# Cross-attention on one core: single score banks, three row-maximum banks, value products in two blocks

**Profiler page.** One profiled execution on the slowest core, in us unless ns is written; L12 is line 12 of the kernel. 1 busy time (PEld: TensorE's weight loads), 2 busy tenths in 40 slices (PEclk: granted clock), 3 DMA queues, 4 the chain that ended last, 5 costly groups with the idle time before them and its releaser, 6 DMA issues. The chain is left out here.

```text
span 2805.0 us, 63430 instructions
## 1 busy us (share of the span) xinstructions
PE 2529.1 (90%) x19829; PEld 1775.4 (63%) x19829; DVE 2130.5 (76%) x4399; ACT 1657.8 (59%) x3296; POOL 691.1 (25%) x892
## 2 busy tenths in 40 slices
PE   5975899999999956999999999798999999999798
PEld 3652566666666534666666666495666666666698
DVE  4458788788788678787887888677788788788676
ACT  2420566666666523666666666524666666666687
POOL 2000332332332101323323322253232233232000
PEclk9979899999999957999999999798999999999899
DMA  5610332332332202322322322103233233231100
GB/s 154 211 55 0 88 75 61 77 74 59 78 74 48 53 3 46 75 71 67 74 68 69 74 67 71 39 0 78 54 84 74 53 84 74 53 74 33 70 1 13
DMA packets 69679, 180.42 MB, mean 64 GB/s; under 512 B 14233, under 2 KB 41229, under 8 KB 69101
## 3 DMA queue, kind: packets, MB, share of 16 engines
q1 hardware_dynamic: 69584, 179.23, 26.0%
HBM read 71.34 MB, written 0.82 MB: 26 GB/s over the span
## 5 line engine op out<-in xcount | busy, mean ns | idle before, releaser
L931 DVE TENSOR_REDUCE attn_mx<-attn_pmax 100x1 f32<-100x484 f32 x2268 | 1423.9, 655 | 242.9 <-PE attn_pmax L741 215.6
L1062 ACT ACTIVATE attn_pbuf<-attn_sc 128x800 f32<-128x800 f32 x1152 | 961.8, 838 | 333.6 <-PE attn_sc L766 314.9
L741 PE MATMUL attn_pmax<-attn_T,attn_R 96*100 96x484 f32 x2268 | 881.1, 422 | 53.9 <-DVE attn_mx L931 45.9
L766 PE MATMUL attn_sc<-attn_R,attn_T 100*128 100x400 f32 (+1 forms) x2304 | 672.6, 374 | 0.3
L741 PEld LDWEIGHTS attn_pmax<-attn_T,attn_R 96*100 96x100 f32 x2268 | 360.3, 165 | 393.8 <-DVE attn_mx L931 329.5
L786 PE MATMUL attn_acc<-attn_pbuf,all_vaug 128*32 128x200 f32 x9288 | 516.3, 339 | 2.0 <-ACT attn_pbuf L1062 1.4
L786 PEld LDWEIGHTS attn_acc<-attn_pbuf,all_vaug 128*32 128x32 f32 x9288 | 241.5, 109 | 225.5 <-issue 169.2
L766 PEld LDWEIGHTS attn_sc<-attn_R,attn_T 100*128 100x128 f32 (+1 forms) x2304 | 361.9, 185 | 19.9 <-issue 10.7
L1134 POOL TENSOR_TENSOR attn_R<-attn_ms,all_mask 4x400 fp32r<-4x400 f32 x192 | 163.5, 852 | 474.0 <-ACT attn_ms L1053 474.0
L1126 POOL TENSOR_TENSOR attn_hl<-attn_qb,attn_hl 32x100 fp32r<-32x100 f32 x192 | 76.4, 398 | 751.1 <-ACT attn_hl L1047 750.9
L1053 ACT ACTIVATE attn_ms<-attn_sc 4x100 f32<-4x100 f32 x192 | 47.3, 246 | 302.6 <-PE attn_sc L766 295.9
(11 more groups left out here) (342 smaller groups left out, 3142.2 us busy)
## 6 DMA issues: line engine op xcount, KB each, us to landing
attn_T<-attn_khi SPq DMA_DIRECT2D x384, 180.5 KB, 3.8
all_cT<-in_ctxT SPq DMA_DIRECT2D x64, 722.0 KB, 4.2
attn_T<-attn_klo SPq DMA_DIRECT2D x192, 180.5 KB, 3.9
bidaf_cN<-in_ctx SPq DMA_DIRECT2D x16, 704.0 KB
ffn_w<-in_L_fc1T SPq DMA_DIRECT2D x1, 2048.0 KB, 8.1
ffn_w<-in_L_fc2T SPq DMA_DIRECT2D x1, 2048.0 KB, 13.1
ffn_bias<-in_L_bias SPq DMA_DIRECT2D x1, 1024.0 KB
all_X<-in_x SPq DMA_DIRECT2D x1, 800.0 KB
```

Of the source, the lines that this page charges most:

```text
L741: nc.tensor.matmul(pmax[0:S, k % 2, 0:MC[c]], R[0:KROWS, g, h, :], T[0:KROWS, par, g, at:at + MC[c]], start=True, stop=True).then_inc(max_ ...
L766: mm = nc.tensor.matmul(sc[0:n, 2 * (j % 2) + i, 0:GQ], T[0:SROWS, par, g, t * P:t * P + n], R[0:SROWS, g, :, :].rearrange("p h s -> p (h ...
L931: dve.tensor_reduce(mx[:, sp, h, c:c + 1], pmax[0:S, k % 2, 0:MC[c]], AX.X, ALU.max)\
L1062: act.activation(pbuf[:, place(g, j), :, :], sc[:, 2 * (j % 2):2 * (j % 2) + 2, 0:GQ], ACT.Exp)\
```

**Old kernel.**

| what | value |
|---|---|
| median of three timed executions | 2807.82 us (2805.99 to 2809.11) |
| the profiled execution's own time | 2806.82 us |
| its span in the profile | 2805.0 us |
| PE busy | 2529.1 us, 90% |
| DVE busy | 2130.5 us, 76% |
| ACT busy | 1657.8 us, 59% |
| POOL busy | 691.1 us, 25% |

**Reference program.**

```python
q = layernorm(x) @ WqT + bq          # 100 x 128 per batch
k = ctx @ WkT + bk                   # 1444 x 128 per batch
v = ctx @ WvT + bv
p = softmax(scale * q_h @ k_h.T)     # 100 x 1444 for each head h and batch
x = x + concat_h(p @ v_h) @ WoT + bo
```

**Patch.** The change acts on the attention of layers 1 to 3.

- `sc` has three banks used singly; each key tile has its own semaphore count and its own exponential of 128x400. Before, two tiles were written into a pair of banks and one exponential of 128x800 took both.
- `pmax` has three banks for the row-maximum chunks.
- The value products of a step come in two blocks of three tile pairs (24 matmuls each); before in three blocks of two (16 each). `pbuf` holds six pairs, before four.
- The row sums are taken at slot 8, before at slot 5; the query, shift and turn matmuls, the key and value chunks and the copy of the sums have new places in the orders of TensorE, VectorE and ScalarE. The start of the phase uses the same three `pmax` banks, and the banks of the layer norm are listed singly.

```diff
-    AV_GROUPS = {1: (4, 5), 3: (0, 1), 5: (2, 3)}
-    AV_HELD = AV_GROUPS[1]
-    RING = 4
+    AV_FIRST, AV_HELD = (0, 1, 2), (3, 4, 5)
+    RING = 6
+    SR, MR = 3, 3
     CH = HG * len(MC)
-    HEADS_SLOT = 5
+    HEADS_SLOT = 8
...
-        sc = a.psum("sc", [P, 4, BANK])
-        pmax = a.psum("pmax", [P, 2, BANK])
+        sc = a.psum("sc", [P, SR, BANK])
+        pmax = a.psum("pmax", [P, MR, BANK])
         acc = a.psum("acc", [P, BANK])
         kv = a.psum("kv", [P, BANK])
-        p_q = sc[0:KROWS, 0, GQ:GQ + S]
-        p_shift = sc[:, 1, GQ:GQ + S]
-        p_heads = pmax[0:S, HEADS_SLOT % 2, BANK - 36:BANK]
-        p_attnT = sc[:, 3, GQ:GQ + S]
+        QUERY_TILE, SHIFT_TILE, TURN_TILE = 2, 10, 11
+        p_q = sc[0:KROWS, QUERY_TILE % SR, GQ:GQ + S]
+        p_shift = sc[:, SHIFT_TILE % SR, GQ:GQ + S]
+        p_attnT = sc[:, TURN_TILE % SR, GQ:GQ + S]
+        p_heads = pmax[0:S, HEADS_SLOT % MR, BANK - 36:BANK]
         p_out = kv[0:S, 0:D]
-        k_banks = [kv, pmax[:, 0, :], pmax[:, 1, :], acc]
-        v_banks = k_banks + [kv, acc]
-        next_k_banks = [kv, acc]
-        first_max_banks = [pmax[:, 0, :], pmax[:, 1, :], sc[:, 2, :], sc[:, 3, :]]
+        k_banks = [pmax[:, 0, :], pmax[:, 1, :], pmax[:, 2, :], kv]
+        v_banks = k_banks + [acc, kv]
+        next_k_banks = [acc, kv]
+        ln_banks = [sc[:, 0, :], sc[:, 1, :], sc[:, 2, :], pmax[:, 0, :]]
...
-        QUERY_PAIR, SHIFT_PAIR, TURN_PAIR = 0, 4, 5
-
-
-
+        LOW_AT = {1: 3, 5: 6, 9: 9}
+        HIGH_AT = {1: 2, 5: 6, 9: 10}
...
-                if not (isinstance(n, int) and n < 2):
-                    pe.wait_ge(max_done, n - 1)
+                if not (isinstance(n, int) and n < MR):
+                    pe.wait_ge(max_done, n - MR + 1)
...
-            def score_pair(par, g, s, b, j, ahead):
-                if j == 0:
+            def score(par, g, s, b, t, ahead):
+                if t == 0:
                     pe.wait_ge(shift_rows, s + 1)
-                pe.wait_ge(probs_ready, PAIRS * (s + 1) + j - 1)
-                if j == QUERY_PAIR + 2 and is_step(s + 2):
-                    pe.wait_ge(q_sb, s + 3)
-                if j == QUERY_PAIR and is_step(s + 2):
+                pe.wait_ge(probs_ready, KT * (s + 1) + t - SR + 1)
+                if t == QUERY_TILE and is_step(s + 2):
                     _, g2, s2, b2 = ahead(2)
                     query(g2, s2, b2)
-                if j == SHIFT_PAIR and is_step(s + 1):
+                if t == SHIFT_TILE and is_step(s + 1):
                     shift(s + 1)
-                if j == TURN_PAIR and g == 0:
+                if t == TURN_TILE and g == 0:
                     turn(par, s)
-                for i in range(2):
-                    t = 2 * j + i
-                    n = tile_rows(t)
-                    mm = nc.tensor.matmul(sc[0:n, 2 * (j % 2) + i, 0:GQ], T[0:SROWS, par, g, t * P:t * P + n],
-                                          R[0:SROWS, g, :, :].rearrange("p h s -> p (h s)"), start=True, stop=True)
-                mm.then_inc(score_psum, 1)
+                n = tile_rows(t)
+                nc.tensor.matmul(sc[0:n, t % SR, 0:GQ], T[0:SROWS, par, g, t * P:t * P + n],
+                                 R[0:SROWS, g, :, :].rearrange("p h s -> p (h s)"), start=True, stop=True)\
+                    .then_inc(score_psum, 1)
 
             def attend_pairs(par, g, s, b, pairs):
                 if pairs[0] == 0:
                     pe.wait_ge(v_done, VU * (b + 1))
                     pe.wait_ge(acc_sb, s + 1)
-                pe.wait_ge(probs_ready, PAIRS * (s + 1) + pairs[-1] + 1)
+                pe.wait_ge(probs_ready, KT * (s + 1) + 2 * pairs[-1] + 2)
...
-                        max_chunk(*ahead(1), k + CH // 2, with_heads=s if k == HEADS_SLOT else None)
+                        max_chunk(*ahead(1), k + CH // 2)
                     elif k >= CH // 2 and is_step(s + 2):
-                        max_chunk(*ahead(2), k - CH // 2)
+                        max_chunk(*ahead(2), k - CH // 2, with_heads=s if k == HEADS_SLOT else None)
                     elif k == HEADS_SLOT:
+                        if is_step(s + 1):
+                            pe.wait_ge(max_done, CH * (s + 2))
...
-                for j in range(0, PAIRS, 2):
-                    score_pair(par, g, s, b, j, ahead)
-                    row_max(2 * j)
-                    for k in range(2 * j, 2 * j + 4):
-                        extra(k)
-                    score_pair(par, g, s, b, j + 1, ahead)
-                    row_max(2 * j + 1)
-                    row_max(2 * j + 2)
-                    attend_pairs(*(ahead(-1) if j == 0 else (par, g, s, b)), AV_GROUPS[j + 1])
-                    row_max(2 * j + 3)
+                score(par, g, s, b, 0, ahead)
+                score(par, g, s, b, 1, ahead)
+                extra(1)
+                row_max(0)
+                score(par, g, s, b, 2, ahead)
+                row_max(1)
+                score(par, g, s, b, 3, ahead)
+                row_max(2)
+                score(par, g, s, b, 4, ahead)
+                row_max(3)
+                attend_pairs(*ahead(-1), AV_HELD)
+                row_max(4)
+                score(par, g, s, b, 5, ahead)
+                row_max(5)
+                score(par, g, s, b, 6, ahead)
+                extra(5)
+                score(par, g, s, b, 7, ahead)
+                row_max(6)
+                score(par, g, s, b, 8, ahead)
+                row_max(7)
+                score(par, g, s, b, 9, ahead)
+                row_max(8)
+                score(par, g, s, b, 10, ahead)
+                row_max(9)
+                extra(9)
+                attend_pairs(par, g, s, b, AV_FIRST)
+                row_max(10)
+                score(par, g, s, b, 11, ahead)
+                row_max(11)
...
-                        if is_step(s + 1):
-                            dve.wait_ge(max_psum, CH * (s + 1) + k + CH // 2 + 1)
+                        if is_step(s + 2):
+                            dve.wait_ge(max_psum, CH * (s + 2) + k - CH // 2 + 1)
                         normalise(par if g else 1 - par, (g - 1) % NG, s)
...
-            def exponential(g, s, b, j):
-                act.wait_ge(score_psum, PAIRS * s + j + 1)
-                if j == SHIFT_PAIR and is_step(s + 1):
+            def exponential(g, s, b, t):
+                act.wait_ge(score_psum, KT * s + t + 1)
+                if t == QUERY_TILE and is_step(s + 2):
+                    query((g + 2) % NG, s + 2)
+                if t == SHIFT_TILE and is_step(s + 1):
                     shift(s + 1)
-                if j == TURN_PAIR and g == 0:
+                if t == TURN_TILE and g == 0:
                     turn(b)
-                act.wait_ge(av_done, PAIRS * (s + 1) + j - RING + 1)
-                act.activation(pbuf[:, place(g, j), :, :], sc[:, 2 * (j % 2):2 * (j % 2) + 2, 0:GQ], ACT.Exp)\
+                act.wait_ge(av_done, PAIRS * (s + 1) + t // 2 - RING + 1)
+                act.activation(pbuf[:, place(g, t // 2), t % 2, :], sc[:, t % SR, 0:GQ], ACT.Exp)\
...
-                    if t % 2:
-                        exponential(g, s, b, t // 2)
-                    if t == 2 and is_step(s + 2):
-                        query((g + 2) % NG, s + 2)
-                    if t == 4:
+                    exponential(g, s, b, t)
+                    if t == 3:
```

More of the change, by code:

```diff
@@ L105, in __init__ @@
     def __init__(self, nc, m, a, pt, quantize=False, add_after=None, first=False, parts=None):
-        self.nc, self.m, self.pt = nc, m, pt
+        self.nc, self.m = nc, m
+        self.banks = pt if isinstance(pt, list) else [pt[:, i, :] for i in range(B // 4)]
         self.parts = parts or self.HALVES
@@ L196, in tensor @@
             pe.wait_ge(self.rounded if self.quantize else self.xn_ready, b + 1)
-            t = self.nc.tensor.transpose(self.pt[:, b // 4, (b % 4) * S:(b % 4 + 1) * S], m.XN[:, b, :],
+            t = self.nc.tensor.transpose(self.banks[b // 4][:, (b % 4) * S:(b % 4 + 1) * S], m.XN[:, b, :],
                                          m.ident[0:S, 0:S])
@@ L205, in scalar @@
             act.activation(self.m.xnT[:, 4 * i:4 * i + 4, :],
-                           self.pt[:, i, 0:4 * S].rearrange("p (b s) -> p b s", b=4), ACT.Copy)\
+                           self.banks[i][:, 0:4 * S].rearrange("p (b s) -> p b s", b=4), ACT.Copy)\
                .then_inc(self.xnT_ready, 1)
@@ L609, in attention_phase @@
              "heads_psum rden_ready attn_part attnT_psum attnT_sb out_psum x_done bo_joined")
-        ln = LayerNorm(nc, m, a, sc, parts=[range(0, 4), range(4, 12), range(12, B)])
+        ln = LayerNorm(nc, m, a, ln_banks, parts=[range(0, 4), range(4, 12), range(12, B)])
         block = ctx.enter_context(nc.Block())
-        QUERY_PAIR, SHIFT_PAIR, TURN_PAIR = 0, 4, 5
+        LOW_AT = {1: 3, 5: 6, 9: 9}
+        HIGH_AT = {1: 2, 5: 6, 9: 10}
         K_SLOTS = {NG - 1: {5: 0, 9: 1}, 0: {1: 2, 5: 3}}
```

(49 more changed lines are left out.)

**Estimate beforehand.** No engine was taken as full: TensorE and VectorE wait for each other in turn. Regaining 0.8 us of VectorE's idle time in each of 192 steps, about 154 us, gave 2655 us, range 2580 to 2790.

**After the run.** Faster: a run takes 5.1% less time than it did.

The changed kernel takes 2663.62 us, the median of four timed executions (2657.33 to 2666.66), against 2807.22 us before (2805.99 to 2809.11): a ratio of 0.9485, 95% interval 0.9467 to 0.9503. The profiled execution took 2657.33 us, its span is 2655.4 us.

The account below looks back on a forecast made before the run.

Parts of the forecast that it names:

- The idle time, forecast at 0.8 us a step back of 2.1: Attention steps: VectorE regains 0.8 of 2.1 us idle a step, about 154 us over 192 steps; the rest stays.
- a floor of 8.4 us: VectorE in an attention step: busy 79.8 of 100 us, so 0.798 x 10.5, about 8.4 us a step at least.
- VectorE should bridge a block of 24, and at the row sums too.: With three row-maximum banks, VectorE has work through a block of about 1.3 us, and at the row sums.
- two or three reductions of 0.655 us in store: With three row-maximum banks, 1.3 to 1.9 us of reductions stand ready for VectorE as a value-product block starts.
- One block start a step also goes.: Value products on TensorE: one block start fewer in each attention step; no size given.
- ScalarE: six exponentials of 5.0 us become twelve of 6.0, mostly hidden.: Exponentials per step cost 6.0 us for 5.0; ScalarE at 67% + 10% stays under VectorE's load, so mostly hidden.
- The way to the other side: ScalarE, stopped for the sums until the block of 24 ends, holds up TensorE: about 2900 us; slower had chance 0.18.

Follow-up runs that it names:

- three blocks at gentle places: Changed kernel with three blocks: held pairs and pairs 2, 3 where its two blocks stand, pairs 0, 1 between score tile 8 and row-maximum chunk 7; 2723.67 us.

**Why the prediction was right, and where its terms were off.**

**The main cause.** The larger part of the 144 us is the third row-maximum bank, by which TensorE and VectorE wait for each other less. The bank alone, in the old order with single score tiles, brought the time from 2806.8 to 2729.7 us: 77 us. In 500 us of attention the weight loads of the chunks then waited 31.6 us for reductions in place of 84.2, VectorE 84.5 us for chunks and row sums in place of 95.1, and TensorE's matmul records filled 496.3 us in place of 485.8. The new order with its two blocks of value products brought the other 66 us, to 2663.6 us. Most of that goes with the number of blocks, since the new order with three blocks at gentle places took 2723.7 us. It can hardly come from waits of TensorE, which had next to none left (496.3 of 500 us filled). What the rows show is less work in TensorE's own stream: two blocks of 24 take 2.46 us a step where three of 16 take 2.67, and the weight loads stand 0.51 us a step ahead of them in place of 0.71. That these make up the 60 us is argued, not isolated by a run. Bank and order need each other: in the new order the same bank is worth 159 us (2822.9 us with two banks), and the new order with two banks and three blocks at their former places took 2945.6 us, 140 us above the kernel before.

**The idle time, forecast at 0.8 us a step back of 2.1.** The sum was 192 x 0.8, or 154 us, for 2655 us; the step became 0.79 us shorter, 10.34 to 9.55 us, and the time 2663.6 us. The size held. Its make-up did not quite. VectorE's listed waits fell by 0.48 us a step, 398.9 to about 306.3 us. The rest of the 0.79 us is not in listed waits: VectorE was busy 400.46 us of the 500 from 400 to 900 us and is now busy 424.14 us; times 10.34 and 9.55 us this makes 8.28 and 8.10 us a step, so 0.18 us is busy time that shrank, its records overlapping more, and about 0.13 us is idle time outside the two listed waits. VectorE's idle time itself thus fell by about 0.61 us a step, not by 0.8, and its busy time, forecast as a floor of 8.4 us, was 8.28 and went down to 8.10. That the 0.8 was met so closely is partly luck. The 0.79 us already has a loss of 43 us in it, 0.22 us a step, which the prediction did not have (ScalarE's loop, below); it also has the block that went, which had no term of its own.

**"VectorE should bridge a block of 24, and at the row sums too."** The bank was given the credit for both, with two or three reductions of 0.655 us in store (three are 1.97 us, not 1.9). At the block it is mostly so: in one block that was followed, TensorE made no row-maximum chunk for 1.48 us and VectorE stood 0.57 us of it. At the row sums it was the wrong cause. With the third bank in the old order VectorE still waited 34.4 us there in 500 us, against 35.8 us with two banks; only the new order, which puts the row sums at slot 8 with one score tile ahead of them, made the wait vanish; with the new order and two banks it was 8.1 us of the 500. There the old order had the key or value matmuls and two score tiles between the chunks. The missing wait was worth little by itself. Two kernels with the third bank and three blocks, one with this wait and one without, took 2729.7 and 2723.7 us, and in the second VectorE waited 75.4 us for the chunks in place of 50.1.

**"One block start a step also goes."** The prediction named this and gave it no price. It was the term that was missing from the sum: with a third block at a gentle place the changed kernel took 2723.7 us, 60 us more, and at the former places 2770.7 us, 107 us more.

**ScalarE: six exponentials of 5.0 us become twelve of 6.0, mostly hidden.** The duration was right, 0.504 to 0.513 us for 400 elements. The price was smaller: records of exponentials that follow each other overlap, so ScalarE's busy time on them rose by 69 us with single tiles alone (961.8 to 1031.0 us), 0.36 us a step and not 1.0. It was hidden entirely: single tiles alone took 2806.8 us against 2805.6 us before, a ratio of 1.0007 (0.9997 to 1.0016).

**The way to the other side**, ScalarE stopped for the sums holding up TensorE, did not come about. The 65 copies of the sums of the first attention layer did wait for the longer block, 37.0 us against 5.5 us before, but no wait of TensorE for them is listed. What held TensorE up was another stop of ScalarE that the prediction did not have: 2.2 us at each jump back of its loop, worth 43 us in all, since the changed kernel with that loop written out took 2620.8 us.

**What stays open.** Three blocks in the new order at gentle places (2723.7 us) and three blocks in the old order (2729.7 us), both with the third bank, are 6 us apart, so the order by itself is worth little; two blocks in the old order at the one place tried took 2897.4 us, because TensorE stood 0.87 us in every step for the negated maxima, a time that a block had filled before. Whether another place would have made the two blocks pay in the old order was not tried. So the 66 us are shown as one piece, order and blocks together; that 60 of them belong to the number of blocks holds for the new order and the places tried there. What is left to gain is open too: with ScalarE's loop written out TensorE's matmul records fill 499.98 of 500 us, so a further gain would have to come from its own work.

**What to carry to other kernels.**

Where two engines pass work through PSUM and each waits for the other in turn, another bank can pay. Here it paid 77 us in one order and 159 us in another, as far as the order kept the stretches without a hand-over on the producing engine near the work that the banks hold (1.48 us without a chunk left VectorE idle for 0.57 us, 2.50 us for 1.80 us). So look in the timeline for the longest stretch between two hand-overs, and move long blocks and extras until there is a hand-over on either side of each. A block can also be what fills the time until another engine's result is there, as before the shift matmul, so look at what stood behind a block before you move it. An order that fits one depth can be worse than the old one at another: change depth and order together, and measure a part alone in the order that it was made for. And as waits go, look at the first instruction behind each loop's jump for an idle time that nothing releases.

**What the runs showed of the hardware.**

A jump back of one engine's loop can cost all of them 2.2 us. In the changed kernel ScalarE stands 2.15 to 2.32 us, mostly with no releaser, between the last exponential of an iteration and the first of the next, and with its loop written out the stops and 43 us are gone. In each of the six stops of the first layer one packet of the instruction queue q14 starts, 0.4 to 0.6 us after ScalarE has gone idle. The kernel before has no such row: its first exponential of an iteration waits, for instance, 1.80 us for a score tile, where those of other steps wait 1.3 to 1.5 us too. From 400 to 890 us it has no packet on that queue, the changed kernel 30. Single tiles alone made ScalarE's body as long (28 packets in that stretch) and cost nothing, so the stop seems to count only where the order has taken ScalarE's other waits away. The instruction fetches grew with the body. Whole executions, from the pages of before, of the changed kernel, and of that with ScalarE's loop written out (packets, MB, share):

```profile
q14 instruction: 44, 0.35, 0.0%
```

```profile
q14 instruction: 139, 1.14, 0.1%
```

```profile
q14 instruction: 84, 0.68, 0.1%
```

The Trainium skill, page "Runtime: NRT & Kernel Launch", section "Instruction fetch mechanics", has the mechanism: prefetch is sequential, and a taken branch to a target outside the held pages forces a fetch "before execution can continue". The traces agree with this: stops of 2.2 us at the jump, each with a packet in it, and none in straight code, which also had 15 packets from 400 to 890 us; 139 packets against 84 in all.

Splitting one instruction in two was almost free when the halves follow each other. An exponential of 128x800 takes 0.838 us and one of 128x400 0.513 us, which by the two rows is 0.81 ns for an element and 0.19 us besides; but two in a row are recorded as 0.90 us together, only 0.06 us more than the one.
